# Attention on one core: four of sixteen key tiles moved to the other row half of TensorE

### What is the reference?

```python
h = _layernorm(x) * (1 + ca) + sa
proj = jnp.einsum('bld,ed->ble', h, w_in)
k_, v_, q_ = (proj[..., :d], proj[..., d:2 * d], proj[..., 2 * d:])
q, k, v = (heads(q_), heads(k_), heads(v_))                 # 16 heads, HD = 16
bias = tisa_bias(offsets, amplitudes, sharpness, l)         # [H, 2048, 2048], depends on i - j alone
logits = jnp.einsum('bhld,bhmd->bhlm', q, k) / sqrt(HD) + bias[None]
attn = jax.nn.softmax(logits, axis=-1)
x = x + ga * jnp.einsum('bhlm,bhmd->bhld', attn, v)         # then the feed-forward part on x
```

### What was edited?

Of every group of four, three tiles (TRIO) stay on rows 64 to 127; the fourth is now one of tiles 12 to 15, on rows 0 to 63, with copies there of q, of the shift rows, of its keys, of `pick` and of the strip of the bias (FAR_WIN wide; the strip of the other half is shorter, NEAR_WIN). The logits signal through two semaphores, one for each half. The items stand beside tiles 0 and 2, `values(0, .)` behind tile 0 and `values(1, .)` behind tile 2, and the far tile comes last. ScalarE copies `p_acc` one exponential earlier. `q_log` is filled by two loads and the far strip by a third on the same queue, the keys and the values of a group by two loads each, and the shift is stored twice. What is left out of the diff are the declarations, the waits on the two semaphores in the queues, and the set-up of the second half.

```diff
@@ -614,10 +614,17 @@
         assert ENTRIES % BANKS == 0
         bank_of = lambda pos: (1 + pos) % BANKS
         of_step = lambda i: (i // (B * NC), i // NC % B, i % NC)
-        MAX_SIDE, LOG_SIDE = 0, ROWS
+        SIDES = (0, ROWS)
+        TRIO = QUAD - 1
+        FAR = TRIO * NQ
+        FAR_AT = FAR * P
+        side_of = lambda n: 1 if n < TRIO else 0
+        tile_of = lambda j, n: j * TRIO + n if n < TRIO else FAR + j
+        NEAR_WIN, FAR_WIN = WIN - NQ * P, WIN - FAR_AT
         def logged(i, kt):
-            return NT * i + kt + 1
+            j, n = kt // QUAD, kt % QUAD
+            return (i * NQ + j) * TRIO + n + 1 if n < TRIO else i * NQ + j + 1
         def turned(i, out_rows_too):
             shifts = min(i + 1, STEPS - 1) + 1
...
@@ -625,7 +632,7 @@
         with ExitStack() as st:
             sb, ps = held(st), psum(st)
-            bias_win = sb("bias_win", [P, 2, WIN], fp16)
+            bias_win = sb("bias_win", [P, 2, NEAR_WIN], fp16)
             sum_tab = sb("sum_tab", [P, 2, TW], fp32)
             q_log = sb("q_log", [P, 2, CH], fp16)
             q_max = sb("q_max", [P, 2, CH], fp16)
...
@@ -697,26 +705,35 @@
                         sp.dma_start(rows[side:side + STACK], scr[b, :, h * HD:(h + 1) * HD, at:at + width]).then_inc(done, 16)
                     def load_q_log(i):
-                        load_rows(q_scr, q_log[:, i % 2, :], LOG_SIDE, i, i % NC * CH, CH, s_qlog[i % 2])
+                        for side in SIDES:
+                            load_rows(q_scr, q_log[:, i % 2, :], side, i, i % NC * CH, CH, s_qlog[i % 2])
+                        h, _, c = of_step(i)
+                        sp.dma_start(bias_win[SIDES[0]:SIDES[0] + ROWS, i % 2, 0:FAR_WIN],
+                                     bass.AP(g_scr, h * G2 + c * CH + FAR_AT, [[H * G2, 2], [1, COLS], [1, FAR_WIN]])).then_inc(
+                                         s_qlog[i % 2], 16)
                     def load_q_max(s):
-                        load_rows(q_scr, q_max[:, s % 2, :], MAX_SIDE, s, s % NC * CH, CH, s_qmax[s % 2])
+                        load_rows(q_scr, q_max[:, s % 2, :], SIDES[0], s, s % NC * CH, CH, s_qmax[s % 2])
                     def load_k_log(i, j):
-                        at = j * QUAD * P
-                        load_rows(k_scr, k_log[:, at:at + QUAD * P], LOG_SIDE, i, at, QUAD * P, s_klog[j])
+                        at, width = j * TRIO * P, TRIO * P
+                        load_rows(k_scr, k_log[:, at:at + width], SIDES[1], i, at, width, s_klog[j])
+                        at = FAR_AT + j * P
+                        load_rows(k_scr, k_log[:, at:at + P], SIDES[0], i, at, P, s_klog[j])
                     def load_k_max(s, hf):
-                        load_rows(k_scr, k_max[:, hf * HW:(hf + 1) * HW], MAX_SIDE, s, hf * HW, HW, s_kmax[hf])
+                        load_rows(k_scr, k_max[:, hf * HW:(hf + 1) * HW], SIDES[0], s, hf * HW, HW, s_kmax[hf])
                     def load_values(i, j):
                         h, b, _ = of_step(i)
-                        sp.dma_start(v_st[:, j * QUAD:(j + 1) * QUAD, 0:HD],
-                                     v_scr[b, j * QUAD:(j + 1) * QUAD, :, h * HD:(h + 1) * HD].rearrange(
-                                         "t p d -> p t d")).then_inc(s_vload[j], 16 * V_DMAS)
+                        for to, tile, count in ((j * QUAD, tile_of(j, 0), TRIO), (j * QUAD + TRIO, tile_of(j, TRIO), 1)):
+                            sp.dma_start(v_st[:, to:to + count, 0:HD],
+                                         v_scr[b, tile:tile + count, :, h * HD:(h + 1) * HD].rearrange(
+                                             "t p d -> p t d")).then_inc(s_vload[j], 16)
                     def logits_done(i, j):
-                        sp.wait_ge(s_log, logged(i, j * QUAD + 3))
+                        sp.wait_ge(s_log[1], logged(i, j * QUAD + TRIO - 1))
+                        sp.wait_ge(s_log[0], logged(i, j * QUAD + TRIO))
                     def items_done(i, count):
                         for r in range(2):
...
@@ -801,31 +818,32 @@
                         to = hf * HW + part * CH
                         for g in range(GROUPS):
                             last = nc.tensor.matmul(p_max[g * COLS:(g + 1) * COLS, x % 2, part * CH:(part + 1) * CH],
-                                                    q_max[MAX_SIDE:MAX_SIDE + STACK, p, at + g * COLS:at + (g + 1) * COLS],
-                                                    k_max[MAX_SIDE:MAX_SIDE + STACK, to:to + CH],
-                                                    start=True, stop=True, tile_position=(MAX_SIDE, g * COLS))
+                                                    q_max[SIDES[0]:SIDES[0] + STACK, p, at + g * COLS:at + (g + 1) * COLS],
+                                                    k_max[SIDES[0]:SIDES[0] + STACK, to:to + CH],
+                                                    start=True, stop=True, tile_position=(SIDES[0], g * COLS))
                         if part == HB - 1:
                             last.then_inc(s_mx[x % 2], 1)
-                    def log_products(p, kt):
-
-                        rows = STACK + SHIFT_ROWS
+                    def log_products(p, j, n):
+
+                        kt, at0, rows = tile_of(j, n), SIDES[side_of(n)], STACK + SHIFT_ROWS
                         for g in range(GROUPS):
                             at = kt * P + g * COLS
-                            nc.tensor.matmul(p_log[g * COLS:(g + 1) * COLS, bank_of(POS_LOG[kt]), :],
-                                             k_log[LOG_SIDE:LOG_SIDE + rows, at:at + COLS],
-                                             q_log[LOG_SIDE:LOG_SIDE + rows, p, :],
-                                             start=True, stop=False, tile_position=(LOG_SIDE, g * COLS))
-
-                    def log_bias(p, kt):
-
+                            nc.tensor.matmul(p_log[g * COLS:(g + 1) * COLS, bank_of(POS_LOG[j * QUAD + n]), :],
+                                             k_log[at0:at0 + rows, at:at + COLS],
+                                             q_log[at0:at0 + rows, p, :],
+                                             start=True, stop=False, tile_position=(at0, g * COLS))
+
+                    def log_bias(p, j, n):
+
+                        kt, at0 = tile_of(j, n), SIDES[side_of(n)]
                         for g in range(GROUPS):
-                            y = kt * P + g * COLS
-                            last = nc.tensor.matmul(p_log[g * COLS:(g + 1) * COLS, bank_of(POS_LOG[kt]), :],
-                                                    pick[LOG_SIDE:LOG_SIDE + ROWS, :],
-                                                    bias_win[LOG_SIDE:LOG_SIDE + ROWS, p, y:y + CH],
-                                                    start=False, stop=True, tile_position=(LOG_SIDE, g * COLS))
-                        last.then_inc(s_log, 1)
+                            y = kt * P + g * COLS - (0 if side_of(n) else FAR_AT)
+                            last = nc.tensor.matmul(p_log[g * COLS:(g + 1) * COLS, bank_of(POS_LOG[j * QUAD + n]), :],
+                                                    pick[at0:at0 + ROWS, :],
+                                                    bias_win[at0:at0 + ROWS, p, y:y + CH],
+                                                    start=False, stop=True, tile_position=(at0, g * COLS))
+                        last.then_inc(s_log[side_of(n)], 1)
                     def values(r, j):
...
@@ -877,30 +895,29 @@
                             first, q = j * QUAD, (j + 2) % NQ
                             has_values = j >= 2 or not begins
                             if p == 0:
-                                take(s_klog[j], 16 * K_DMAS)
+                                take(s_klog[j], 16 * KLOG_DMAS)
                             for n in range(QUAD):
-                                kt, x = first + n, 2 * j + n // 3
-                                item = more and n in (0, 3)
-                                bank(kt)
-                                log_products(p, kt)
+                                x = 2 * j + n // 2
+                                item = more and n in (0, 2)
+                                bank(first + n)
+                                log_products(p, j, n)
                                 if item:
                                     slot(x)
                                     max_part(x, p, 0)
-                                if n == 1:
-                                    if has_values:
-                                        if q > 0:
-                                            take(s_pv, 1)
-                                        elif not begins:
-                                            take(s_acc, 1)
-                                        if p == (0 if q < 2 else 1):
-                                            take(s_vload[q], 16 * V_DMAS)
-                                        values(0, q)
```

(56 more changed lines are left out.)

### What did one profiled run look like?

How to read it: one execution, slowest core, us unless ns; L and a number is a source line. 1 busy time by engine, 2 the same in 40 slices (tenths; PEclk the granted TensorE clock), 3 DMA queues, 4 the chain that set the end, 5 groups by cost and what they waited for, 6 DMA issues and landing times. The chain is left out here.

```text
span 4479.7 us, 174097 instructions
## 1 busy us (share of the span) xinstructions
PE 4036.1 (90%) x69912; PEld 2022.1 (45%) x69912; DVE 3424.8 (76%) x5890; ACT 2755.3 (62%) x5354; POOL 979.2 (22%) x2644
## 2 busy tenths in 40 slices
PE   2397899999999999999999999999999996788888
PEld 1164344444444444444444444444444442455555
DVE  6533777777787877777777877777777775999998
ACT  1154577777777777777777777777777774222222
POOL 0000123222222223232222222232323223000000
PEclk7598899999999999999999999999999998899999
DMA  3244122121212122222212121222222111000000
GB/s 100 61 158 153 41 51 62 46 61 44 61 45 60 47 58 54 51 58 50 60 44 62 44 61 45 59 53 54 56 50 61 45 45 51 9 13 13 13 14 14
DMA packets 391544, 238.25 MB, mean 53 GB/s; under 512 B 275426, under 2 KB 365922, under 8 KB 388962
## 3 DMA queue, kind: packets, MB, share of 16 engines
q0 software_dynamic: 146432, 116.42, 10.4%
q1 hardware_dynamic: 242418, 117.69, 9.7%
q10 hardware_dynamic: 2544, 2.76, 0.2%
HBM read 191.11 MB, written 44.64 MB: 53 GB/s over the span
## 5 line engine op out<-in xcount | busy, mean ns | idle before, releaser
L992 DVE CUSTOM_DVE_ANT_0 half_out<-p_max,sum_tab 128x1024 bf16<-128x1024 f32 x2048 | 2490.0, 1225 | 769.2 <-PE p_max L803 766.2
L969 ACT ACTIVATE probs<-p_log 128x512 f32<-128x512 f32 x4096 | 2223.8, 597 | 796.6 <-PE p_log L824 774.1
L834 PE MATMUL p_acc<-probs,v_st 64*32 64x512 f32 x16384 | 2178.3, 600 | 46.8 <-PEq L792 21.4
L815 PE MATMUL p_log<-q_log,k_log 50*32 50x512 f16 x16384 | 1627.8, 384 | 55.2 <-PEq L792 50.0
L824 PE MATMUL p_log<-bias_win,pick 64*32 64x512 f16 x16384 | 1629.1, 383 | 2.7 <-issue 2.7
L803 PE MATMUL p_max<-k_max,q_max 48*32 48x512 f16 x16384 | 1286.6, 385 | 43.2 <-PEq L792 34.8
L815 PEld LDWEIGHTS p_log<-q_log,k_log 50*32 50x32 f16 x16384 | 494.8, 90 | 874.1 <-issue 729.2
L834 PEld LDWEIGHTS p_acc<-probs,v_st 64*32 64x32 f32 x16384 | 441.0, 105 | 234.1 <-issue 170.7
L803 PEld LDWEIGHTS p_max<-k_max,q_max 48*32 48x32 f16 x16384 | 374.9, 89 | 215.5 <-issue 122.7
L824 PEld LDWEIGHTS p_log<-bias_win,pick 64*32 64x32 f16 x16384 | 425.7, 91 | 91.7 <-issue 23.4
L1047 POOL DMA_DIRECT2D q_log<-shiftT x256 | 163.4, 638 | 1019.5 <-ACT shiftT L960 1013.2
(11 more groups left out here) (131 smaller groups left out, 2922.5 us busy)
## 6 DMA issues: line engine op xcount, KB each, us to landing
bias_win<-g_scr POOLq DMA_DIRECT2D x256, 316.0 KB, 9.0
sum_tab<-g_sum_scr POOLq DMA_DIRECT2D x64, 496.0 KB, 4.9
q_scr<-part SPq DMA_DIRECT2D x32, 384.0 KB, 2.4
k_scr<-part SPq DMA_DIRECT2D x32, 384.0 KB, 2.7
k_max<-k_scr SPq DMA_DIRECT2D x128, 96.0 KB
q_max<-q_scr SPq DMA_DIRECT2D x256, 48.0 KB
k_log<-k_scr SPq DMA_DIRECT2D x256, 48.0 KB
q_log<-q_scr SPq DMA_DIRECT2D x256, 48.0 KB
```

What stands on the lines that cost most here:

```text
L815: nc.tensor.matmul(p_log[g * COLS:(g + 1) * COLS, bank_of(POS_LOG[kt]), :], k_log[LOG_SIDE:LOG_SIDE + rows, at:at + COLS], q_log[LOG_SIDE: ...
L834: last = nc.tensor.matmul(p_acc[g * VW:(g + 1) * VW, :], v_st[r * ROWS:(r + 1) * ROWS, kt, :], probs[r * ROWS:(r + 1) * ROWS, kt, :], star ...
L969: nc.scalar.activation(probs[:, kt, :], p_log[:, bank_of(POS_LOG[kt]), :], ACT.Exp).then_inc(s_bank, 1)
L992: nc.vector.tensor_tensor_reduce(out=half_out[:, x % 2, :], in0=p_max[:, x % 2, :], in1=sum_tab[:, h % 2, at:at + HW], scale=1.0, scalar=- ...
```

### What were the times without the change?

| | before |
|---|---|
| time, median of 3 runs (range) | 4465.57 us (4437.53 to 4467.42) |
| profiled execution, its own time | 4481.45 us |
| its span in the trace | 4479.7 us, mean granted clock 0.958 |
| TensorE matmul busy | 4036.1 us (90%) |
| VectorE busy | 3424.8 us (76%) |
| ScalarE busy | 2755.3 us (62%) |
| GpSimd busy | 979.2 us (22%) |
| exponentials, first to last start | 470.8 to 3759.7 us |

### What happened to the run time?

New time over old: 1.0053, so slower.

| | before | changed |
|---|---|---|
| time, median (range), 11 runs each | 4463.72 us (4437.53 to 4478.04) | 4487.27 us (4475.52 to 4500.87) |
| ratio, 95% interval | | 1.0053 (1.0034 to 1.0072) |
| profiled execution, span | 4479.7 us | 4499.1 us |
| mean granted clock | 0.958 | 0.941 |
| TensorE waits behind its sequencer, 600 to 3400 us | 59.9 us | 152.6 us |

The change makes the kernel 0.5% slower. The forecast was 154 us faster.

What follows compares the result with a forecast made beforehand. The prediction took the order of TensorE's work on one row half as the bound. A gain of 0.7 us less 0.1 us a step, times 256, is 154 us, so 4310 us, between 4210 and 4430.

Steps and rivals of the forecast that it cites:

- A group gets 0.17 us shorter, 0.7 us a step: On TensorE's rows 64 to 127, moving two sets of each group to rows 0 to 63 saves 0.8 slot, 0.17 us.
- 0.1 us a step is given back at the copy of `p_acc` and the banks: The copy is awaited a tile sooner, and the far tile's exponential queues behind it holding a bank: 0.1 us a step lost.
- The extra loads and the second store are off the path: The added loads and the shift's second store cost nothing as long as they land within the step.
- ScalarE's wait before the far exponential: Slower case: this wait for `values(1)` passes through the three banks, costing 1.1 us a step, about 4570 us; chance of slower 0.10.

### Why was the prediction wrong?

The main cause of the measured outcome is the load of the far strip of the bias, as one load of 64 rows on SyncE's queue ahead of the keys. It makes the keys of the next batch entry land 11.4 and 14.3 us after their issue at every second entry, TensorE waits 2.4 to 8.3 us each time until they are there, and behind the long wait that was looked at it ran at 1.2 GHz for over 4 us. Taking this load out of the changed kernel takes it from 4487 to 4330 us; putting it alone into the kernel before takes that from 4461 to 4637 us; and the same bytes split into two loads that spread over 16 signals each bring the changed kernel to 4350 us, 2.6% faster than before.

- *A group gets 0.17 us shorter, 0.7 us a step.* Right for the group that was read, which takes 2.52 us against 2.69 us, and wrong by half for the step. Of the four groups of a step the last gains 0.18 us on the mean, this one 0.12, the one with the copy of `p_acc` 0.09, and the one in which a step begins loses 0.06. A pair of undisturbed steps went from 24.84 to 24.17 us, 0.33 us a step or 86 us over 256 steps. What holds the group in which a step begins was not tested.
- *0.1 us a step is given back at the copy of `p_acc` and the banks, so the order brings 154 us.* The mechanism is there: the products behind the copy start 0.76 us after the bias ahead of them (2009.50 to 2010.26), where it is 0.27 us in the group before. The group with the copy gains 0.05 to 0.11 us less than 0.17, which is the size of the term. The net was oversized: with the reloads of keys and the strip left out, the new order runs 119 us below the old, 0.47 us a step instead of 0.6. With all loads but the strip the gain is 134 us (4463.7 to 4329.5). That this is near 154 us is in part luck, since only 86 us of it is the shorter undisturbed step. The rest is worked out and not measured by itself: TensorE's waits and the low clock behind them, which the forecast did not count. From 600 to 3400 us the waits fall from 59.9 to 50.1 us, and by the clock records the low clock outside of them loses 30 us of full speed in the kernel before and 3 us here (a microsecond at 0.50 counts half). Scaled to the attention the two make some 43 us.
- *It would end slower if ScalarE's wait before the far exponential passed on and cost over 0.7 us a step.* It did end slower, but not by this: undisturbed pairs of steps got shorter, 24.2 us against 24.8.
- *The extra loads and the second store are off the path as long as they land within the step.* This is the step that failed, and it cost 158 us. It priced the added loads at nothing if they land within the step. The far strip does not always do so: of the 29 waits of over 2 us that ended with the keys, 22 had begun before the strip was there, and of the 128 us of such waits from 600 to 3400 us some 48 us had passed when the semaphore of q and the strip was complete. And it left out who stands behind the strip, which is what ended every one of these waits: the keys of tile group 0 have one buffer, are loaded some 8 us before they are wanted, and already landed late in the kernel before, which loses 34 us to them (4461 to 4427 us with keys loaded once). The profile before showed this: from 600 to 3400 us TensorE's products waited 43.3 us behind its own sequencer, up to 5.3 us at a time. A load that at times had no slack at all was on the queue to which 124 KB a step were added.

The run without the strip splits the outcome in two: 134 us won by the order with its other loads, 158 us lost by the strip. Some 120 us of the loss are waiting: from 600 to 3400 us TensorE waits 152.6 us with the strip and 50.1 us without, 102.5 us in 2800, scaled to the 3290 us of the attention. The two profiled executions differ by 176 us (spans of 4499.1 and 4323.1 us), so in them 56 us are left. I put these down to the low clock behind the waits (granted clock 0.96 from 600 to 3400 us with the strip, 1.00 without). The clock records allow it: outside of the waits the clock loses 67 us of full speed in these 2800 us with the strip and 3 us without. This share was only worked out, not measured by itself.

Why the delay hits every second batch entry was not tested by itself. The Trainium skill (DMA: Bandwidth & Descriptors, Why a DMA increments its semaphore by 16 and not by 1) says that a load goes through the largest number of engines up to 16 that divides the slowest dimension of both sides, that the hardware queues take the lowest-numbered engines, and that GpSimd's take the next ones in turn. By it, each near strip and shift store takes 2 engines in turn, 6 a step where it was 4. That would bring the near strip back onto the same engines after four steps before, and after eight steps with the change; by that rule the far strip and the keys would share engines with it at every second batch entry. The landings agree: 9.4, 9.1 and 9.2 us before (b=0, 1, 3), 11.4, 6.0 and 6.1 us after. With the strip on GpSimd's queue it is 8 engines a step, and the landings are even again, 8.7 to 9.2 us. The turns do not come from the far strip: without it the changed kernel has 8.6, 3.8 and 3.7 us, and with it added to the kernel before they are even, 11.4, 11.9 and 12.0 us. No record here names the engine of a packet.

### What carries over to other kernels?

When a change adds a load, ask which loads stand behind it on its queue, and how much slack the tightest of them has. An idle row released by the sequencer's own wait can be a load that is already late; the semaphore updates tell. Look at how a load is spread as well as at its bytes: 64 rows as 2 x 32 from two places in memory signalled 3 times and cost 158 us a run, while the same bytes as two plain loads of 32 rows signalled 32 times and cost 20 us. Count the groups of a whole step and not the best one: one gained 0.17 us, four gained 0.33. And a gain in the steady step (0.33 us in 12.4) is soon eaten by a wait of 2 to 8 us in every eighth step, so count both.

### What did the runs show of the hardware?

- A load on another queue can hold up a small one for many us: the strip, issued at 1600.46, was moved only from 1608.59 on, when the near strip of GpSimd's queue was through, with the DMA engines at 0.28 of their time on the mean (1596 to 1609.8). The Trainium skill (DMA: Bandwidth & Descriptors, Queues, rings and completion order) says that an engine takes turns between its queues packet by packet. The packet records agree: from 1605.07 on, packets of q, which stand ahead of the strip in its queue, and of the near strip start by turns, a pair every 0.36 us (q at 1605.07, 1605.44, 1605.81 and 1606.16, near strip at 1605.13, 1605.49, 1605.85 and 1606.21). By themselves q's packets took 0.05 us and the keys' 0.02 and 0.04 us; the near strip's took 0.30 us and more.
- The same added load costs different amounts in kernels that differ little: 176 us in the kernel before, 158 us in the changed kernel, 20 us when split.
- Moving a load to the other queue made the keys land evenly and made a new wait: 4438 us, where splitting it gave 4350.
- During a wait of 8 us TensorE's clock fell to 1.2 GHz, and it stayed there for the 4 us behind it (0.50 granted from 1618 to 1622 us).
